# Expert-choice layers: every expert on every token with zero gates, in place of gathered tokens

**Profile.** How to read it: one execution, slowest core, us unless ns; L and a number is a source line. 1 busy time by engine, 2 the same in 40 slices (tenths; PEclk the granted TensorE clock), 3 DMA queues, 4 the chain that set the end, 5 groups by cost and what they waited for, 6 DMA issues and landing times. The chain is left out here.

```text
span 2152.9 us, 42219 instructions
## 1 busy us (share of the span) xinstructions
PE 1550.3 (72%) x11456; PEld 917.3 (43%) x11472; DVE 1149.8 (53%) x3365; ACT 873.4 (41%) x1849; POOL 894.5 (42%) x1434
## 2 busy tenths in 40 slices
PE   3964899999787227876167999988598796029774
PEld 1332455555333014544034666644365463025543
DVE  5555777777546691110646777737587404771110
ACT  2534566666544142111153666646254232043110
POOL 3532344444244036877014555530244010047775
PEclk9977999999898658888588999977799898559887
DMA  1007011111002002333262111105332002003333
GB/s 50 0 5 264 25 38 38 38 42 33 1 10 66 13 1 67 60 60 45 55 234 54 46 45 51 47 2 183 99 115 73 10 0 79 0 28 63 60 60 65
DMA packets 131099, 119.73 MB, mean 56 GB/s; under 512 B 16499, under 2 KB 118264, under 8 KB 130986
## 3 DMA queue, kind: packets, MB, share of 16 engines
q1 hardware_dynamic: 108490, 102.00, 15.2%
q0 software_dynamic: 22528, 16.79, 5.8%
HBM read 63.31 MB, written 56.62 MB: 56 GB/s over the span
## 5 line engine op out<-in xcount | busy, mean ns | idle before, releaser
L1575 DVE TENSOR_REDUCE attw_minus_max<-attw_banks 128x1 f32<-128x384 f32 (+1 forms) x512 | 222.3, 485 | 68.6 <-PE attw_banks L1387 62.3
L1540 ACT ACTIVATE attw_weights<-attw_banks 128x384 f32<-128x384 f32 (+1 forms) x512 | 196.1, 435 | 92.3 <-PE attw_banks L1403 92.1
L1347 POOL TENSOR_SCALAR_AFFINE_SELECT attw_weights<-attw_weights 128x256 f32<-128x256 f32 x384 | 149.8, 406 | 191.0 <-ACT attw_weights L1540 190.3
L1575 DVE TENSOR_REDUCE two_minus_max<-two_banks 128x2 f32<-128x512 f32 (+1 forms) x256 | 154.7, 622 | 80.4 <-PE two_banks L1387 72.2
L1347 POOL TENSOR_SCALAR_AFFINE_SELECT two_weights<-two_weights 128x512 f32<-128x512 f32 x224 | 137.3, 634 | 140.0 <-ACT two_weights L1540 140.0
L1381 PE MATMUL attw_banks<-attw_k_rows,attw_q_rows 112*128 112x384 bf16 (+1 forms) x512 | 156.4, 306 | 37.4 <-DMA attw_k_rows<-k_stack 32.1
L1540 ACT ACTIVATE two_weights<-two_banks 128x512 f32<-128x512 f32 (+1 forms) x256 | 138.2, 541 | 88.1 <-PE two_banks L1403 87.2
L1403 PE MATMUL attw_banks<-attw_q_rows,attw_k_rows 118*128 118x384 bf16 (+1 forms) x512 | 154.2, 305 | 7.5 <-DMA attw_q_rows<-attw_max_rows 4.5
L1381 PE MATMUL two_banks<-two_k_rows,two_q_rows 112*128 112x256 bf16 (+1 forms) x512 | 93.3, 264 | 24.9 <-DMA two_k_rows<-k_stack 23.6
L846 POOL DMA_INDIRECT acc_rows<-ffn1m_y,ffn1m_ids_added x64 | 100.3, 1567 | 21.9 <-issue 19.4
L846 POOL DMA_INDIRECT acc_rows<-ffn0m_y,ffn0m_ids_added x64 | 100.0, 1562 | 22.0 <-issue 19.1
(11 more groups left out here) (532 smaller groups left out, 3693.7 us busy)
## 6 DMA issues: line engine op xcount, KB each, us to landing
two_q_rows<-q_stack SPq DMA_DIRECT2D x128, 96.0 KB, 2.2
two_k_rows<-k_stack SPq DMA_DIRECT2D x128, 96.0 KB, 2.3
attw_q_rows<-q_stack SPq DMA_DIRECT2D x64, 96.0 KB, 2.2
attw_k_rows<-k_stack SPq DMA_DIRECT2D x64, 96.0 KB, 2.2
q_stack<-two_parts SPq DMA_DIRECT2D x16, 384.0 KB, 2.6
k_stack<-two_parts SPq DMA_DIRECT2D x16, 384.0 KB, 3.0
acc_rows<-all_x SPq DMA_DIRECT2D x2, 2048.0 KB, 9.3
ffn0m_w<-in_F SPq DMA_DIRECT2D x16, 256.0 KB, 3.1
```

Of the source, the lines that this page charges most:

```text
L1347: ins = pool.affine_select(out=o, in_=o, compare_op=ALU.is_ge, fill=0.0, base=base, pattern=[[0, per2], [over_q, P]], channel_multiplier=o ...
L1540: act.activation(pt[:, (g * U2 + n) % NB, hh * per1 * w:(hh + 1) * per1 * w] .rearrange("p (h w) -> p h w", w=w), src, ACT.Exp, scale=SCAL ...
L1575: dve.tensor_reduce(nmax[:, g % 2, i, at:at + per1], ps[:, (g * U1 + n) % 3, :].rearrange("p (m w) -> p m w", w=W)[:, :, 0:w], AXX, ALU.ma ...
```

**Timings so far.**

| | us |
|---|---|
| time before, median of 3 runs | 2162.89 (2160.94 to 2163.03) |
| span of the profiled execution | 2152.9 |
| first expert-choice layer: normalization, choice, experts | 682 to 710, 710 to 824, 824 to 1038 |
| second expert-choice layer: normalization, choice, experts | 1795 to 1823, 1823 to 1936, 1936 to 2153 |
| mean granted clock of TensorE over the span | 0.849 |
| busy: TensorE 72%, VectorE 53%, GpSimd 42%, ScalarE 41% of the span | |

**Computes.**

```python
def _L1_ffn_ref(x, Wr, W1, b1, W2, b2):
    ...
    N = B * S
    k = max(MIN_CAPACITY, ceil(N * CAPACITY_FACTOR / E))
    xt = x.reshape(N, D)
    scores = jax.nn.softmax(xt @ Wr, axis=-1)
    G, idx = jax.lax.top_k(scores.T, k)
    X_in = xt[idx]
    h = jax.nn.gelu(jnp.einsum('ekd,edh->ekh', X_in, W1) + b1[:, None, :], approximate=False)
    X_e = jnp.einsum('ekh,ehd->ekd', h, W2) + b2[:, None, :]
    contrib = (G[..., None] * X_e).reshape(E * k, D)
    out = jnp.zeros((N, D), dtype=x.dtype).at[idx.reshape(-1)].add(contrib)
    return out.reshape(B, S, D)
...
x = x + 0.5 * _L0_ffn_ref(_layernorm(x, axis=-1), ...)
x = x + _L0_attn_ref(_layernorm(x, axis=-1), ...)
x = x + 0.5 * _L0_ffn_ref(_layernorm(x, axis=-1), ...)
x = x + 0.5 * _L1_ffn_ref(_layernorm(x, axis=-1), ...)
x = x + _L1_attn_ref(_layernorm(x, axis=-1), ...)
x = x + 0.5 * _L1_ffn_ref(_layernorm(x, axis=-1), ...)
```

**Change tried.** Token lists, gathers and scatter-adds are gone. The threshold search stays as it was; from it a gate for each token and expert is made, which is zero where the expert did not choose the token. The normalized x is kept transposed in SBUF (`xT_all`), as are the weights of all eight experts, which the normalization stage loads. One stage, `dense_experts`, then runs 64 units: 8 chunks of 512 tokens, and for each all 8 experts in a row. TensorE has one step of the search between the first layer of unit n and the second layer of unit n - 1. The outputs of the first 24 units are copied by ScalarE and kept in SBUF, as the gates are not known yet; later VectorE adds gate times output to x, four tiles a unit, and the kept ones beside the new. The bias of the second layer is one matmul for a unit, where it was four. The copies of x to DRAM and back are gone; in the last layer each finished chunk of x is stored to the output.

```diff
@@ -487,21 +487,24 @@
-def choose_tokens(nc, C, name, logits, cap, slot_id, slot_gate):
+def dense_experts(nc, C, name, x, xT_all, logits, cap, w1, b1col, w2, bias_at, out=None):
     nt, E = logits.shape[1], 8
-    HI = cap // P
-    F = 5
+    nch = nt // 4
+    NC = 4
+    UNITS = E * nch
+    KEPT = 3 * E
     UN = 5
     with Stage(nc, name) as st:
         ps = st.banks()
+        h = st.sb("hidden", [P, 2, NC, SEQ])
+        y_kept = st.sb("y_kept", [P, KEPT, SEQ])
         top = st.sb("top", [P, nt])
         ex = st.sb("exps", [P, nt, E])
         score = st.sb("score", [P, E, nt])
         score_g = st.sb("score_groups", [P, 2, E, 16])
         score_T = st.sb("score_T", [P, 2 * P])
         found, add = (st.sb(n, [P, 1], U32) for n in ("found", "digit_kept"))
         cand, kept = (st.sb(n, [P, 3], U32) for n in ("candidates", "digits_kept"))
...
+        s_cnt, s_sum, s_eq, s_pre = st.sem("count_ready"), st.sem("sum_ready"), st.sem("mask_ready"), st.sem("prefix_ready")
+        s_h, s_gelu, s_y = st.sem("hidden_ready"), st.sem("gelu_ready"), st.sem("y_ready")
+        s_kept, s_acc, s_out = st.sem("y_kept"), st.sem("y_added"), st.sem("out_stored")
+        p_sum, p_half, p_sum2 = ps[:, 6, 0:3], ps[:, 6, 8:8 + 2 * E], ps[:, 6, 32:32 + E]
+        p_turn = ps[:, 7, 0:2 * P]
+        p_pre, p_tot = ps[:, 7, 0:E * nt], ps[:, 7, 256:256 + E * nt]
+        adds_after, total = {}, 0
+        for n in range(KEPT, UNITS):
+            total += 4
+            adds_after[n] = total
+            if n - KEPT < KEPT:
+                total += 4
+                adds_after[n - KEPT] = total
+        def wait_y_bank(pe, n):
+            if n < 2:
+                return
+            if n - 2 < KEPT:
+                pe.wait_ge(s_kept, n - 1)
+            else:
+                pe.wait_ge(s_acc, adds_after[n - 2])
         with nc.Block() as block:
...
+            @block.tensor
+            def _(pe):
+                def first(n):
+                    c, e = divmod(n, E)
+                    for j in range(NC):
+                        if n:
+                            pe.wait_ge(s_gelu, (n - 1) * NC + j + 1)
+                        pe.matmul(ps[:, j, :], w1[:, e, j * P:(j + 1) * P], xT_all[:, c * SEQ:(c + 1) * SEQ],
+                                  start=True, stop=True).then_inc(s_h, 1)
+                def second(n):
+                    e = n % E
+                    pe.wait_ge(s_gelu, n * NC + NC)
+                    wait_y_bank(pe, n)
+                    bank = ps[:, 4 + n % 2, :]
+                    pe.matmul(bank, C["ones_bf"][0:3, :],
+                              spread(C["bias_rows"][:, bias_at + e * D:bias_at + (e + 1) * D], 4, 1),
+                              start=True, stop=False, skip_group_check=True)
+                    for k in range(4):
+                        for j in range(NC):
+                            mm = pe.matmul(bank[:, k * P:(k + 1) * P], h[:, n % 2, j, k * P:(k + 1) * P],
+                                           w2[:, e, j, :], start=False, stop=False, skip_group_check=True)
+                    mm.then_inc(s_y, 1)
+                def search(k):
+                    if k == 0:
+                        pe.wait_ge(s_score, 3)
+                        for g in range(2):
+                            mm = pe.transpose(p_turn[:, g * P:(g + 1) * P],
+                                              score_g[:, g, :, :].rearrange("p e t -> p (e t)"), C["ident"][:, :])
+                        mm.then_inc(s_turned, 1)
+                    elif k <= DIGITS:
+                        pe.wait_ge(s_cnt, 3 * k)
+                        pe.matmul(p_sum, C["one_expert"][:, :], cnt[:, :], start=True, stop=True).then_inc(s_sum, 1)
+                    elif k == DIGITS + 1:
+                        pe.wait_ge(s_halves, 1)
+                        pe.matmul(p_half, C["ones"][:, :], half_of[:, :, :].rearrange("p k e -> p (k e)"),
+                                  start=True, stop=True).then_inc(s_sum, 1)
+                    elif k == DIGITS + 2:
+                        pe.wait_ge(s_cnt, 3 * DIGITS + 1)
+                        pe.matmul(p_sum2, C["ones_bf"][:, :], n_above[:, :], start=True, stop=True).then_inc(s_sum, 1)
+                    elif k == DIGITS + 3:
+                        pe.wait_ge(s_eq, 1)
+                        m = equal[:, :, :].rearrange("p e t -> p (e t)")
+                        pe.matmul(p_pre, C["upto_bf"][:, :], m, start=True, stop=True)
+                        pe.matmul(p_tot, C["ones_bf"][:, :], m, start=True, stop=True).then_inc(s_pre, 1)
+                for n in range(UNITS):
+                    first(n)
+                    if n >= 1:
+                        search(n - 1)
+                        second(n - 1)
+                second(UNITS - 1)
             @block.scalar
             def _(act):
                 act.wait_ge(s_shift, 1)
                 act.activation(ex[:, :, :], ex[:, :, :], ACT.Exp).then_inc(s_exp, 1)
...
...
@@ -690,293 +677,50 @@
                 dve.wait_ge(s_sum, DIGITS + 2)
                 step(dve.tensor_scalar(room[:, :], p_sum2, -1.0, float(cap), ALU.mult, ALU.add))
...
+                dve.wait_ge(s_pre, 1)
+                tot = p_tot.rearrange("p (e t) -> p e t", e=E)
+                step(dve.tensor_copy(scan[0][:, :, PAD + 1:], tot[:, :, 0:nt - 1]))
+                a, s = 0, 1
+                while s < nt:
+                    step(dve.tensor_tensor(scan[1 - a][:, :, PAD:], scan[a][:, :, PAD:],
+                                           scan[a][:, :, PAD - s:PAD + nt - s], ALU.add))
+                    a, s = 1 - a, 2 * s
+                step(dve.tensor_tensor(pos[:, :, :], p_pre.rearrange("p (e t) -> p e t", e=E),
+                                       scan[a][:, :, PAD:], ALU.add))
                 step(dve.tensor_tensor(pos[:, :, :], pos[:, :, :], spread(room[:, :], nt, 2), ALU.is_le))
...
-def expert_mlps(nc, C, name, x, xn_rows, acc_rows, slot_id, slot_gate, W1, b1col, W2, bias_at, out=None):
...
+                step(dve.tensor_tensor(pos[:, :, :], equal[:, :, :], pos[:, :, :], ALU.mult))
+                step(dve.tensor_tensor(pos[:, :, :], above[:, :, :], pos[:, :, :], ALU.add))
+                step(dve.scalar_tensor_tensor(gates[:, :, :].rearrange("p t e -> p e t"), score[:, :, :], 0.5,
+                                              pos[:, :, :], ALU.mult, ALU.mult))
+                def add_unit(n, src):
+                    c, e = divmod(n, E)
+                    for k in range(4):
+                        t = c * 4 + k
+                        before = adds_after.get(last.get(c), 0)
+                        if before:
+                            dve.wait_ge(s_acc, before - 3 + k)
+                        dve.scalar_tensor_tensor(x[:, t, :], src[:, k * P:(k + 1) * P], gates[:, t, e:e + 1], x[:, t, :],
+                                                 ALU.mult, ALU.add).then_inc(s_acc, 1)
+                    last[c] = n
+                last = {}
+                for n in range(KEPT, UNITS):
+                    dve.wait_ge(s_y, n + 1)
+                    add_unit(n, ps[:, 4 + n % 2, :])
+                    if n - KEPT < KEPT:
+                        dve.wait_ge(s_kept, n - KEPT + 1)
+                        add_unit(n - KEPT, y_kept[:, n - KEPT, :])
             @block.sync
             def _(sp):
...
                 if out is not None:
+                    rows = out.rearrange("(t p) d -> p t d", p=P)
+                    for c in sorted(range(nch), key=lambda c: adds_after[c * E + E - 1]):
+                        sp.wait_ge(s_acc, adds_after[c * E + E - 1])
+                        sp.dma_start(rows[:, c * 4:c * 4 + 4, :], x[:, c * 4:c * 4 + 4, :]).then_inc(s_out, 16)
+                    sp.wait_ge(s_out, 16 * nch)
...
@@ -2122,8 +1866,6 @@
         x = st.sb("x", [P, nt, D])
         logits = st.sb("logits", [P, nt, 8])
         wg, bg, wr = st.sb("wg", [P, 8]), st.sb("bg", [P, 8]), st.sb("wr", [P, 8])
-        xn_rows = nc.dram_tensor("xn_rows", [nt * P, D], F32, kind="Internal").ap()
-        acc_rows = nc.dram_tensor("acc_rows", [nt * P, D], F32, kind="Internal").ap()
         make_constants(nc, C, row_biases, loads=[
             (x[:, :, :], a["x"].rearrange("b (t p) d -> p (b t) d", p=P)), (wg[:, :], a["Wg"]), (wr[:, :], a["Wr"]),
             (bg[:, :], a["bg"].broadcast_to([P, 8]))])
@@ -2136,14 +1878,15 @@
         def ffn(name, out=None):
             with Stage(nc, name + "S") as t:
-                slot_id = t.sb("slot_id", [P, 8, 8], U32)
-                slot_gate = t.sb("slot_gate", [P, 8, 8])
+                xT = t.sb("xT_all", [P, nt * P])
+                w1, w2 = t.sb("w1", [P, 8, 4 * D]), t.sb("w2", [P, 8, 4, D])
                 b1col = t.sb("b1col", [P, 8, 4])
-                norm_stage(nc, C, name + "n", x, router=wr[:, :], logits=logits, norm_to_dram=xn_rows,
-                           x_to_dram=acc_rows, loads=[(b1col[:, :, :], a["c_fb1"])])
```

(172 more changed lines are left out.)

96 lines of the change are left out of this document (removed).

**Predicted.** TensorE's fp32 matmuls were to set the pace: 28 us normalization, 64 units at 8.05 (515) and some 8 make 551 a layer, 193 more, twice; 2163 + 386 = 2549, plus a few for weights and code: 2555 us, range 2515 to 2620.

**After the run.** Slower: a run takes 14.7% more time than it did.

The kernel takes 2481.08 us after the change (median of 4 runs, 2467.20 to 2481.76), against 2161.91 us before (median of 4 runs): a ratio of 1.147, 95% interval 1.143 to 1.150. It is slower by 319 us.

The account below looks back on a forecast made before the run.

Parts of the forecast that it names:

- The main cause of the slowdown: Expert-choice layers: 64 units instead of 16, all in fp32 on TensorE, 515 us of a 551 us layer.
- What hides behind the matmuls: Expert units: a 2.6 us search step per unit hides behind matmuls; GELU and additions are shorter than a unit.
- the price of a unit: Expert units on TensorE: about 8.05 us each, priced from the dense MLP's same shapes, at a granted clock of 1.00.
- The forecast's terms for first layer, bias and second layer: One expert unit: 3.45 us first layer, 0.25 one bias matmul, 4.3 second layer without its four bias matmuls.
- The forecast of two layers, 1102 us: Both expert-choice layers, 551 us each: 28 normalization, 515 units, some 8 start, first scores, last additions and store.
- The forecast by its terms: Whole kernel: 2163 us before plus 193 us for each of two layers, 386 in all, gives 2549 us.
- The six microseconds added for weights and code: Whole kernel: a few microseconds on top of 2549 us for loading 4 MB of weights and longer straight-line code.
- a lower granted clock: Long run of matmuls: a clock granted below 1.00 would bring the range's upper end, 2620 us.
- 7.15 us a unit and 2435 us: Expert units: the price if 128-column matmuls cost no more per column than 512-column ones, and the kernel time then.

**Why the prediction had the direction right and the time too high.**

Forecast were 2555 us, in a range of 2515 to 2620; 2481 were measured, against 2162 before.

**The main cause of the slowdown was seen.** Each layer now runs 64 units of 512 tokens on TensorE where it ran 16. TensorE was busy for 193 us of a layer's 358 before, and for 499 us of 512 to 515 after. With two of the eight chunks left out (32 fewer units in the kernel) the two layers together took 236.5 us less, 7.4 us a unit, which leaves some 35 us of the first layer for everything else, 27 of them normalization. So the 64 units are nearly all of the layer's length. A unit did become cheaper, 7.5 us against 13.4 before (214 us for 16 units, paced by GpSimd, which was busy for 160 of them with indirect transfers), and the 114 us of search and index building went from the path altogether. But four times the units at a bit over half the price, 485 us with their start and end, is more than the 330 us of both stages before. The layers take 154.3 and 157.8 us more.

**What hides behind the matmuls was right.** The prediction held that one step of the search per unit, GELU and the additions would not set the pace. In 170 us of the search's stretch TensorE was busy for 170.00 us, and for 270.00 us of 270 later, at a granted clock of 1.00. A unit with a step of the search in it is no longer than one without (first layers start at 729.66 and 737.19 us, and at 865.46 and 872.98). The normalization with 4 MB of weights to load stayed at 27 us, and straight-line code left no gap on TensorE in these stretches.

**The step that failed is the price of a unit: 8.05 us forecast, 7.5 measured.** The price was read off the dense MLP, whose second layer has a bias matmul of 3 rows ahead of each four fp32 matmuls. The prediction took out the four at 0.16 us each, the time from such a matmul's start to the next one's, put in one wide one at 0.25, and kept the 1.09 us of each four fp32 matmuls as the price of fp32 work. But wherever such a matmul breaks the row of fp32 matmuls, these 1.09 us hold a part of the price of that break. Four fp32 matmuls in an unbroken row take 0.92 us, sixteen 3.68. With the four small bias matmuls put back between the groups a unit took 8.41 us and the layers 57.5 us more each; with the same four set side by side ahead of the sixteen it was 7.53 us; with none, 7.01. So each of the three breaks that the change does away with costs 0.29 us net ((8.41 - 7.53) / 3), where the forecast had taken out 0.13 (0.39 in all). The unit of the dense MLP takes 3.48 + 4.94 = 8.42 us; less 0.39 that is 8.03, less three times 0.29 it is 7.55. The forecast's terms for first layer, bias and second layer were 3.45, 0.25 and 4.3, and measured are 3.53, 0.31 and 3.68. (The three forecast terms add up to 8.00; the 8.05 that was used is a slip worth 6 us over 128 units.) The forecast of two layers, 1102 us, was 75 us above the measured 1027, and 68 of these are the unit's price (128 times 0.53).

**The rest of the sum.** The forecast by its terms was 2549 us. Minus 75 for the layers, plus 14.3 for the fifth sublayer, whose code is the same and whose mean granted clock was 0.86 where it had been 0.89, and minus 8 because the profile's span before was 10.0 us under the median used as the base and the span after only 1.8 under its own, gives 2480 us; 2481 were measured. The fifth sublayer's 14 us made the miss look smaller than the error in the layers was. The six microseconds added for weights and code were not needed. The range was drawn upwards, for a lower granted clock, but the clock was 1.00 in the units. The unit's price, taken from a row with other neighbours, could err downwards: the prediction itself named 7.15 us a unit and 2435 us, for second layers that cost no more per column than first ones, and yet the range ended at 2515. The measured 7.52 lies between the two prices.

**Why a break costs.** It is not the change between bf16 and fp32: with bf16 matmuls of 128 rows in the same places a unit was 7.45 us. With fp32 matmuls of 3 rows there it was 9.44 us. It is the 3 rows between neighbours of 128; other numbers of rows were not tried. In the timelines of 128-row neighbours the weight load starts 0.05 to 0.11 us ahead of its matmul, under the matmul before it; at a 3-row matmul the load starts with its own matmul, and so does the first load behind it. That a load is not taken ahead where the number of rows changes is what these starts show; why the chip orders it so was not tried. The Trainium skill, "TensorE: Matmul & The Clock Gate", section "Part 3: Packing small matmuls — row/col tiling", states that a weight load overlaps with matmuls in flight only when its row group differs. The traces here do not agree with the "only": loads for the same 128 rows do start 0.05 to 0.11 us ahead, and it is where the number of rows changes that they do not.

**A check on the price of a matmul.** The Trainium skill, "FP8 and Floating Point Precision", section "TensorE Precision Notes", states that true FP32 takes four passes through the array. By that rule an estimate at 2.4 GHz is 4 x 512 / 2.4 = 853 ns for a matmul of 512 columns and 213 ns for one of 128. The trace agrees: 0.86 us for the first (3.44 us for four), and 0.22 to 0.23 us for the second in an unbroken row. The 0.27 us that the prediction used (4.3 us for 16) is over this, and the difference is a part of the break's price.

**What to carry to other kernels.**

Computing densely what was gathered pays only if the time per unit of tokens falls by more than the number of units grows: divide the present stage by the new number of units before anything else (here (358 - 35) / 64 = 5.0 us a unit was needed, and 7.5 were paid). A price taken from another stage is the price of a pattern: look at what stands between the instructions there and whether the new code keeps it. Keep matmuls with few rows, such as a bias by ones, together or fold them into one wide one; each one in the midst of full ones cost about 0.3 us here.

**What the hardware showed that was not expected.**

- A 3-row matmul of 128 columns between full fp32 matmuls adds 0.35 us to TensorE in bf16 ((8.41 - 7.01) / 4) and 0.61 in fp32 ((9.44 - 7.01) / 4), a 128-row one in bf16 only 0.11 ((7.45 - 7.01) / 4). Four 3-row bf16 matmuls in a row take 0.32 us, the same as one of 512 columns (0.31).
- The same code of the fifth sublayer took 748 to 769 us in eight profiled executions of kernels that differ elsewhere, and its length goes with the granted clock of TensorE. Over its first 748 us the mean was 0.86 and 0.87 in the two longest (769.2 us after the change, 768.2 with no bias), 0.88 in one of 759.8, 0.89 in four of 754.9 to 756.2, and 0.90 in the shortest (748.1 us, with four bias matmuls side by side). The longest and the shortest (window, length, busy time of TensorE, of its weight loads, VectorE, ScalarE and GpSimd, granted clock, share of the DMA engines, GB/s):

```profile
1195.10:1943.10 748.00, 617.25 (x5367) 378.23 (x5367) 448.17 (x1229) 350.91 (x636) 236.33 (x450) 0.86 0.22 70
```

```profile
1195.80:1943.80 748.00, 612.05 (x5472) 380.76 (x5472) 451.02 (x1234) 358.18 (x645) 236.34 (x450) 0.90 0.22 70
```

- No single stage decides it. In the same 16 us of its first projection stage TensorE, equally busy (14 us of 16), had a granted clock of 0.89 in three kernels, 0.68 and 0.57 in one each, and 0.52, nearly all the time at 1.2 GHz, in three; but two of these three took only 755.3 and 755.4 us. Before and after the change alike TensorE had been busy for only 1.2 us in the 30 us at the start of that sublayer. Runs of one kernel differ as well: after the change 2467.20 us came with a mean granted clock of 0.939 over the whole kernel, and 2481.05 us with 0.934. So a difference of this size need not come from the change. What decides how soon the clock rises again stays open.
